# Straight programs on all engines, and two operations placed sooner, in a chunked state-space block

## What was changed

The loops of all five engines become Python loops, so that every pass is written out with constant block numbers. ScalarE's exponential (`inverse_products`) goes ahead of the square and copy of unit 4, where it stood behind them. TensorE's `dt_rows` goes between units 5 and 6, where it stood behind unit 7.

```diff
-            with sp.Fori(1, NB - 1) as b:
+            for b in range(1, NB - 1):
                 weights(b, 1)
                 steps_of(b + 1)
...
                 if after:
                     product(b + 1, 0, 5)
+                    dt_rows(b + 1)
                     product(b + 1, 0, 6)
                     sums(b + 1, 0, 2)
                     product(b + 1, 0, 7)
-                    dt_rows(b + 1)
                     sums(b + 1, 0, 3)
...
-            with pe.Fori(1, NB - 1) as b:
+            for b in range(1, NB - 1):
                 first_half(b, True)
                 second_half(b, True, True)
...
                 logarithms(b)
-                rows_out(b, 0, 3, 5)
+                rows_out(b, 0, 3, 4)
                 inverse_products(b)
-                rows_out(b, 0, 5, 8)
+                rows_out(b, 0, 4, 8)
                 roots(b, 0)
...
-            with act.Fori(1, NB - 1) as b:
+            for b in range(1, NB - 1):
                 first_half(b, True)
                 second_half(b, True)
...
-            with pool.Fori(1, NB) as b:
+            for b in range(1, NB):
                 states(b - 1)
                 operand_sums(b)
...
-            with dve.Fori(1, NB - 1) as b:
+            for b in range(1, NB - 1):
                 block_steps(b, True, True)
```

## What the kernel has to compute

```python
dt = jnp.clip(jax.nn.softplus(params[..., 0] + dt_bias), DT_MIN, DT_MAX)
A = jnp.exp(A_log)
bc = jnp.einsum('bti,oi->bto', value, W_bc).reshape(Bsz, Tlen, H, 4, N)
bc = bc / (jnp.sqrt(jnp.sum(bc * bc, axis=-1, keepdims=True)) + EPS)
def step(carry, inp):
    S = 1.0 / (1.0 + dt_t[..., None] * k_t[..., None] + (dt_t * dt_t)[..., None] * A)
    z = S[..., None] * (z - dtE * A[None, :, :, None] * s + dtE * (Bz_t[..., None] * u_t[:, :, None, :]))
    s = s + dtE * z + dtE * (Bx_t[..., None] * u_t[:, :, None, :])
    y = jnp.einsum('bhn,bhnd->bhd', Cz_t, z) + jnp.einsum('bhn,bhnd->bhd', Cx_t, s)
    return ((z, s), y)
```

## Baseline

| | before |
|---|---|
| median of 3 runs | 954.27 us (945.51 to 955.4) |
| profiled execution, its own time | 949.01 us |
| span of the profile | 947.2 us |
| granted TensorE clock, mean | 0.89 of full |
| DVE busy | 802.2 us, 85% |
| PE busy | 701.8 us, 74% |
| PE weight loads busy | 537.2 us, 57% |
| ACT busy | 455.7 us, 48% |
| POOL (GpSimd) busy | 389.1 us, 41% |
| chain that ended last | PE 50%, issue 18%, DVE 18%, ACT 7% |

### One profiled run, no edit

The page is one execution under the profiler, slowest core; times in us unless marked ns, Lnnn a source line. Parts: engine busy times, 40 slices in busy tenths (PEclk is TensorE's granted clock), DMA queues, the critical chain, the costliest instruction groups (busy, mean ns, idle before and its releaser), DMA issues.

```text
span 947.2 us, 38905 instructions
## 1 busy us (share of the span) xinstructions
PE 701.8 (74%) x16816; PEld 537.2 (57%) x16816; DVE 802.2 (85%) x1619; ACT 455.7 (48%) x629; POOL 389.1 (41%) x577
## 2 busy tenths in 40 slices
PE   3258867877778777878877787876876888735688
PEld 2246656665656555666656665655555666514556
DVE  5669987999987998989997998899897999998622
ACT  2175646446553637354733655363734565440232
POOL 3000154284427244446426442724435544843800
PEclk9988997999889989997999889997999899866579
DMA  5013301310112103110211012210211011010001
GB/s 202 5 65 95 97 1 47 99 46 11 48 53 60 43 3 98 51 48 7 67 60 49 28 37 65 70 32 3 88 60 49 6 49 47 4 31 4 4 3 45
DMA packets 19112, 44.52 MB, mean 47 GB/s; under 512 B 3072, under 2 KB 9360, under 8 KB 18800
## 3 DMA queue, kind: packets, MB, share of 16 engines
q1 hardware_dynamic: 18928, 41.82, 13.9%
HBM read 39.13 MB, written 2.49 MB: 44 GB/s over the span
## 4 chain that ended last, share of the span: by engine, by line
PE 50%; issue 18%; DVE 18%; ACT 7%; POOL 2%; DMA 0%; ACTq 0%; DVEq 0%; POOLq 0%
PE ps L444 23%; PE ps L544 9%; DVE ps L1217 5%; PE ps L460 5%; DVE AB L1217 2%; DVE ZS L1179 2%; PE ps L406 2%; DVE rec_t L1175 2%; DVE E L1217 2%; PE ps L746 2%; PE ps L735 1%; DVE E L1258 1%; ACT AB L765 1%; PE ps L480 1%; PE ps L381 1%
## 5 line engine op out<-in xcount | busy, mean ns | idle before, releaser
L444 PE MATMUL ps<-V,w_ring 128*128 128x256 f32 x1024 | 286.8, 435 | 49.2 <-issue 22.9
L444 PEld LDWEIGHTS ps<-V,w_ring 128*128 128x128 f32 x1024 | 214.8, 218 | 102.0 <-issue 49.2
L822 ACT ACTIVATE sq<-ps 128x512 f32<-128x512 f32 x128 | 76.3, 597 | 154.8 <-PE ps L444 154.5
L1179 DVE TENSOR_TENSOR ZS<-ZS,rec_t 128x128 f32<-128x128 f32 x512 | 148.4, 328 | 0.0
L1175 DVE TENSOR_TENSOR rec_t<-AB,ZS 128x128 f32<-128x128 f32 x512 | 145.6, 323 | 0.3
L544 PE MATMUL ps<-C,raw 32*32 32x32 f32 x8192 | 92.9, 198 | 58.0 <-issue 40.4
L544 PEld LDWEIGHTS ps<-C,raw 32*32 32x32 f32 x8192 | 83.3, 110 | 77.3 <-issue 76.9
L1008 POOL TENSOR_TENSOR C<-AB,raw 128x1024 f32<-128x1024 f32 x32 | 75.6, 2389 | 68.6 <-DVE AB L1217 68.6
L1045 POOL TENSOR_TENSOR st_all<-hist,kin 128x128 f32<-128x128 f32 x64 | 37.1, 580 | 141.0 <-ACT kin L879 136.6
L832 ACT ACTIVATE raw<-ps 128x512 f32<-128x512 f32 x128 | 75.2, 593 | 26.0 <-PE ps L544 20.6
L1217 DVE TENSOR_TENSOR ps<-raw,ps 128x1024 f32<-128x1024 f32 x64 | 78.1, 1220 | 5.5 <-PE ps L480 5.4
(11 more groups left out here) (163 smaller groups left out, 1296.5 us busy)
## 6 DMA issues: line engine op xcount, KB each, us to landing
w_ring<-in_w_bc SPq DMA_DIRECT2D x64, 512.0 KB, 3.6
x_scratch<-raw SPq DMA_DIRECT2D x1, 1024.0 KB, 3.9
xt<-in_x SPq DMA_DIRECT2D x8, 128.0 KB, 2.1
out_y<-C SPq DMA_DIRECT2D x4, 256.0 KB, 2.2
x<-x_scratch SPq DMA_DIRECT2D x7, 128.0 KB, 3.3
coef<-in_sel SPq DMA_DIRECT2D x1, 512.0 KB, 4.2
w_conv<-in_conv_w SPq DMA_DIRECT2D x1, 512.0 KB, 4.6
w_ring<-in_w SPq DMA_DIRECT2D x2, 256.0 KB, 2.9
```

What stands on the lines that cost most here:

```text
L444: mm = pe.matmul(ps[:, 6 + u % 2, TB * i:TB * i + TB], weights[:, half, P * g4:P * g4 + P], V[:, half, :], start=(half == 0), stop=(half = ...
L822: act.activation(sq[:, u % 3, :], ps[:, 6 + u % 2, :], ACT.Square).then_inc(sq_ready, 1)
L1179: dve.tensor_tensor(two_ways(ZS, *new, r), two_ways(ZS, *old, r), rec_t[:, gh], op).then_inc(rec_a, 1)
```

## On the chip

New time over old: 0.9693, so faster.

| | before | after |
|---|---|---|
| median | 954.84 us (4 runs, 945.51 to 959.67) | 923.89 us (4 runs, 920.98 to 929.09) |
| ratio to before | 1 | 0.9693 (95% interval 0.9603 to 0.9784) |
| span of the profile | 947.2 us | 927.3 us |
| DVE busy | 802.2 us | 819.0 us |
| DVE idle (span less busy) | 145.0 us | 108.3 us |

The change saves 31 us by the medians. VectorE (DVE) lost 36.7 us of idle time and gained 16.8 us of busy time for the same 1,619 instructions; the difference is those 19.9 us. All runs used here are fast ones but one of the kernel before, 959.04 us, which is slow and left out.

What follows compares the result with a forecast made beforehand. The prediction took VectorE, 85% busy, to carry the steady blocks, its few waits being what a block can lose. Seam waits summed to 45 us; less some 15%, about 38 us remained, giving 916 us, range 901 to 937.

Steps and rivals of the forecast that it cites:

- TensorE's 4.25 us ahead of a pass: Halt of TensorE before a new pass's first product, taken to be its loop jump; straight programs remove it.
- the scores' wait of 4.24 us: VectorE's wait in mid-recursion for TensorE's late scores, 4.24 us, claimed to go at each of five jumps back.
- its wait of 3.10 us: VectorE's halt before a block's first operation, put down to the exponential; claimed to go, 3.10 us at five jumps back.
- the sum: 8.27 us at each of five jumps back, 41 us, plus 2.18 us at entry and exit, 4 us: 45 us.
- The step-size rows' 0.93 us: VectorE's wait for these rows at a seam, claimed to go with rows two products sooner: 0.93 us, five jumps back.
- A deduction of 15%: Taken off the 45 us because TensorE's later work, one unit behind the exponential, may bring back part of the scores' wait.
- the three waits of the sum: VectorE's waits per jump back: 3.10 us for the exponential, 0.93 us for step-size rows, 4.24 us for the scores.
- The way to a slower kernel: Straight code halts like the jump; products wait out the exponential's 3.91 us at seven seams: 981 us; slower by over 1% 0.04.

## Looking back

### Why the prediction was right in direction and in range, and where its steps were off

The main cause: VectorE stood still at the seams between blocks, for the exponential and for TensorE's late scores, and both waits shrank. From the trace before to the trace after, its wait for the exponential fell from 24.0 to 5.1 us and its wait for the scores from 35.4 to 22.5 us: 31.8 of the 36.7 us of idle time that it lost. The mean granted TensorE clock, 0.890 and 0.893, did not change. The two parts of the change add up: the two moves alone gave 13 us (943.3 against 956.5 us), all loops written out alone 19 us (937.0 against 956.5 us), both together 31 us (923.9 against 954.8 us).

The forecast was 916 us within 901 to 937; 923.9 us was measured. Step by step:

**TensorE's 4.25 us ahead of a pass is its jump, and straight code removes it: right.** It stood 4.10 to 4.35 us there at each of the five jumps, and not at the loop's first pass, nor where the loop is left, so the loop's waits on counted values alone do not make it. Straight, its weight loads follow after 0.41 us, and with TensorE's loop alone written out and the moves in place, its longest halt at that line is 2.1 us. The Trainium skill says in "Runtime: NRT & Kernel Launch", section "Instruction fetch mechanics", that a taken branch whose target is outside the window already fetched stalls the engine until it is fetched. The trace agrees that the halt belongs to the jump; that fetching fills it is not shown here by any row. TensorE's loop is most of what the loops cost: writing it out alone, with the moves in place, took the time from 943.3 to 930.6 us, 12.7 of the 19.4 us down to the whole change, which was measured at another time.

**Each seam gives back the scores' wait of 4.24 us in full, 21 us in all: too much.** Over the seven seams the block's first wait for the scores fell from 24.05 to 7.30 us, by 16.75 us. What remained goes with halts of TensorE inside straight code: where those between a block's start and its first scores sum to 1.6 to 2.1 us, VectorE waits 0 to 0.7 us, and where they sum to 4.0 to 4.6 us, 1.2 to 3.9 us. In the block that took 105.5 us (timeline of after, all engines):

```profile
478.05 0.53 PE L544 MATMUL ps<-C,raw 32*32 32x32 f32 x21 [3.35 <-issue]
...
492.20 1.23 DVE L1264 TENSOR_TENSOR E<-ps,causal 128x1024 f32<-128x1024 f32 x1 [3.90 <-PE ps L544]
```

TensorE stands 3.35 us within a run of tiny matmuls, waiting for nothing that is shown, and VectorE then waits 3.90 us for its scores. TensorE's halts of this kind sum to 86.1 us after and 94.3 us before: the jump's went, others came.

**The exponential one unit sooner ends before VectorE's last transpose, and its wait of 3.10 us goes: right on the wait, wrong on its worth.** The wait vanished at all seven seams, 18.9 us. But the operation behind it, VectorE's first of the block, now starts 1.5 us before GpSimd has ended its additions, and takes 3.68 us in place of 2.29: 9.4 us over seven seams came back. The run that made VectorE wait for GpSimd there showed it: 2.40 us again, after 1.59 us of idle at the seam read, at 927.2 us in all. In the four kernels with the exponential sooner and no such wait the operation's median is 3.62 to 3.69 us, in the two with TensorE's loop written out and no move 2.29 us. The Trainium skill, "SBUF — State Buffer", section "Who interferes with whom", has it that a VectorE operation with two inputs from SBUF contends with a GpSimd operation that reads SBUF. The trace agrees: both inputs of this one lie in SBUF, as do those of GpSimd's additions, and it took 3.68 us beside them and 2.29 us without. This is the term the sum lacked. The forecast counted an ended wait as time won, and did not ask which engine had been working alone in it.

**The same happened in the recursion, which the sum left out.** The page of after:

```profile
L1179 DVE TENSOR_TENSOR ZS<-ZS,rec_t 128x128 f32<-128x128 f32 x512 | 152.1, 336 | 0.0
L1175 DVE TENSOR_TENSOR rec_t<-AB,ZS 128x128 f32<-128x128 f32 x512 | 150.5, 333 | 0.3
...
L1050 POOL TENSOR_TENSOR st_all<-st_all,across 128x128 f32<-128x128 f32 x112 | 82.8, 759 | 4.4
```

And of before:

```profile
L1179 DVE TENSOR_TENSOR ZS<-ZS,rec_t 128x128 f32<-128x128 f32 x512 | 148.4, 328 | 0.0
L1175 DVE TENSOR_TENSOR rec_t<-AB,ZS 128x128 f32<-128x128 f32 x512 | 145.6, 323 | 0.3
...
L1050 POOL TENSOR_TENSOR st_all<-st_all,across 128x128 f32<-128x128 f32 x112 | 54.6, 507 | 4.4
```

The first two grew by 8.6 us; the third is part of GpSimd's state steps. Before, GpSimd did 28 us of its state steps while VectorE stood waiting for the scores, after only 12 us; now VectorE works on beside it. Of the 1,024 operations of the two lines 351 ran beside GpSimd before and 513 after, and those that did not took 0.28 us on average in both kernels. The growth came with TensorE's straight program: with the moves alone the two lines took 292.2 us (294.0 us before), with TensorE's loop alone written out 302.5 us. With the 9.4 us of the block's first operation these 8.6 us make 18.0 us, and VectorE's whole busy time rose by 16.8 us. For the recursion the cause is read from this overlap; no run took GpSimd's steps away.

**The step-size rows' 0.93 us at each of five seams: mis-sized.** That wait existed at three seams of the kernel before, only two of them jumps back, 2.9 us in total. With the rows put back and all else changed, VectorE waited for them once, 1.3 us, at 927.6 us in all. The row that stood for five seams was one of three.

**A deduction of 15%, for TensorE's later work queuing behind the exponential: half of what it had to be, and for another reason.** The sum was 45 us and some 7 us were taken off; 31 us came by the medians, 19.9 us from trace to trace; what made the other 11 us is in neither trace, and single executions of before lay between 945.5 and 959.7 us. In the traces the three waits of the sum shrank by 38.6 us, and VectorE's slower work beside GpSimd gave back 16.8 us of that as busy time. A unit queued behind the exponential did not: TensorE's waits for ScalarE's copies ahead of its products with `W_bc` rose from 16.8 to 21.7 us, but those for its squares fell from 16.2 to 5.5 us. So it is in part luck that the forecast came within 8 us: the deduction stood for a cost that did not arise, in place of one that did.

There was also a longer end: from the last such operation to the end 162.8 us before and 169.0 us after, of which 1.3 us is that operation itself. Two waits for TensorE make up another 4 us (3.44 to 4.75 us for the scores, 7.79 to 10.51 us ahead of the feed-forward weights). The latter is 10.2 to 11.8 us in every kernel here whose TensorE program was straight, and 7.8 and 8.1 us in the two with its loop; why, stays open.

**The way to a slower kernel, straight code halting as the jump does: half seen.** Straight code does halt, up to 3.35 us, but not at the seam and not more in sum, so it cost part of the gain and no more. The products did not wait out the exponential either: their waits for ScalarE just named fell from 33.0 to 27.2 us in sum.

### What to carry to other kernels

A loop's jump on the engine with the longest program is worth looking for in the trace: a halt of fixed length, at the same line in every pass, with nothing waited for, and gone where the loop is left. Write that engine's program out first, then the rest. Before crediting an ended wait, list what the neighbour engine did during it: where VectorE and GpSimd both read SBUF, part of the wait can return as slower operations, here 16.8 of 36.7 us. And count a wait over all its occurrences, not from one row.

### What was not expected of the hardware

- Straight programs do not free TensorE of halts without a visible cause: 86.1 us in after, up to 3.35 us, about half of it in runs of 32 x 32 matmuls, against 94.3 us with the loop.
- VectorE's jump back cost nothing that shows: with its loop kept and the exponential early, the first operation of a block waited at no seam.
- Two GpSimd products that took 0.83 us when VectorE was idle took 4.92 us beside VectorE's 3.68 us operation and the one after it: the loss is on both sides, and GpSimd's busy time rose from 389.1 to 439.1 us.
